# An output bias moved from GpSimd's additions into TensorE's sums in PSUM

**Trace summary.** How to read it: one execution, slowest core, us unless ns; L and a number is a source line. 1 busy time by engine, 2 the same in 40 slices (tenths; PEclk the granted TensorE clock), 3 DMA queues, 4 the chain that set the end, 5 groups by cost and what they waited for, 6 DMA issues and landing times.

```text
span 2173.3 us, 32158 instructions
## 1 busy us (share of the span) xinstructions
PE 2103.5 (97%) x10134; PEld 939.9 (43%) x10134; DVE 1779.7 (82%) x2803; ACT 1611.2 (74%) x3204; POOL 1200.7 (55%) x971
## 2 busy tenths in 40 slices
PE   8999999999999999999999999999999999989977
PEld 3444444444444444444444444444444444434422
DVE  8877887979889787887978889788897978876777
ACT  5777778787787777778777787777778787786565
POOL 0526466463755637466363764637566363765746
PEclk9999999999999999999999999999999999999988
DMA  6400001010000100001010000100001010000000
GB/s 214 151 5 28 12 20 40 1 49 11 30 30 20 40 1 31 29 20 40 1 49 11 30 30 20 33 8 30 30 20 40 1 49 11 20 20 20 20 20 20
DMA packets 15353, 68.15 MB, mean 31 GB/s; under 512 B 1952, under 2 KB 3616, under 8 KB 9936
## 3 DMA queue, kind: packets, MB, share of 16 engines
q1 hardware_dynamic: 15184, 66.10, 8.7%
HBM read 49.32 MB, written 16.78 MB: 30 GB/s over the span
## 4 chain that ended last, share of the span: by engine, by line
PE 80%; DVE 9%; issue 7%; ACT 2%; POOL 1%; DVEq 0%; ACTq 0%; POOLq 0%
PE work L1180 9%; PE work L1181 9%; PE work L1182 9%; PE work L1303 9%; PE work L1291 8%; PE work L1292 8%; PE work L1304 8%; PE acc L1180 4%; PE acc L1181 4%; PE acc L1182 4%; DVE ffn_tmp L916 3%; DVE xT_ring L809 2%; DVE zT L936 2%; PE work L1322 1%; PE acc L1239 1%
## 5 line engine op out<-in xcount | busy, mean ns | idle before, releaser
L916 DVE SCALAR_TENSOR_TENSOR ffn_tmp<-work,par,ffn_tmp 128x512 f32<-128x512 f32 x768 | 573.8, 747 | 181.3 <-PE work L1292 148.9
L1114 POOL TENSOR_TENSOR zT<-zT,tmp 128x512 f32<-128x512 f32 x416 | 553.6, 1339 | 142.8 <-ACT tmp L570 139.0
L1107 POOL TENSOR_TENSOR f_ring<-ffn_tmp,f_ring 128x512 f16<-128x512 f32 x256 | 296.9, 1160 | 464.9 <-ACT f_ring L555 464.8
L936 DVE SCALAR_TENSOR_TENSOR zT<-work,par,zT 128x512 f32<-128x512 f32 x544 | 403.8, 745 | 130.1 <-PE work L1304 128.2
L570 ACT ACTIVATE tmp<-work,par 128x512 f32<-128x512 f32 x416 | 284.4, 684 | 256.1 <-PE work L1304 255.6
L1303 PE MATMUL work<-f_ring,q 128*128 128x512 f16 x1024 | 389.7, 381 | 10.8 <-DVE ffn_tmp L916 1.7
L1291 PE MATMUL work<-nT,q 128*128 128x512 f16 x1024 | 391.4, 382 | 8.4 <-ACT tmp L533 2.0
L1292 PE MATMUL work<-nT,q 128*128 128x512 f16 x1024 | 390.3, 381 | 0.0
L1304 PE MATMUL work<-f_ring,q 128*128 128x512 f16 x1024 | 388.1, 379 | 0.0
L1180 PE MATMUL work<-xT_ring,win 128*128 128x512 f16 x992 | 376.7, 380 | 5.8 <-DVE xT_ring L809 3.6
L1181 PE MATMUL work<-xT_ring,win 128*128 128x512 f16 x992 | 376.3, 379 | 0.0
(11 more groups left out here) (109 smaller groups left out, 2804.6 us busy)
## 6 DMA issues: line engine op xcount, KB each, us to landing
xr<-x_dram SPq DMA_DIRECT2D x16, 1024.0 KB, 4.8
out_dram<-x1b SPq DMA_DIRECT2D x15, 1024.0 KB, 3.8
conv_acc<-xT_dram SPq DMA_DIRECT2D x28, 512.0 KB, 3.7
x1b<-q_dram SPq DMA_DIRECT2D x4, 1024.0 KB, 5.0
ffn_tmp<-q_dram SPq DMA_DIRECT2D x4, 1024.0 KB, 4.8
ffn_tmp<-win_dram SPq DMA_DIRECT2D x2, 1024.0 KB, 9.0
xr<-xT_dram SPq DMA_DIRECT2D x2, 512.0 KB, 5.2
x1b<-win_dram SPq DMA_DIRECT2D x2, 512.0 KB, 6.5
```

Of the source, the lines that this page charges most:

```text
L916: nc.vector.scalar_tensor_tensor(fa[:, s % 2, :], bank(c, "fc1", (s, g))[:, :], col(COL_S1 + KD * s + g), fa[:, s % 2, :], ALU.mult, ALU.a ...
L936: nc.vector.scalar_tensor_tensor(zT[:, m, :], src[:, :], scale, zT[:, m, :], ALU.mult, ALU.add).then_inc(s_zd, 1)
L1107: nc.gpsimd.tensor_tensor(f_ring[:, s % 3, 1, :], fs[:, s % 2, :], f_ring[:, s % 3, 0, :], ALU.subtract).then_inc(s_flo, 1)
L1114: nc.gpsimd.tensor_tensor(zT[:, m, :], zT[:, m, :], tmp[:, m - 2, :], ALU.add).then_inc(s_zp, 1)
```

**Starting point.**

- median of 3 runs: 2175.9 us (2175.89 to 2176.16)
- profiled execution: its time, its span: 2175.37 us, 2173.3 us
- TensorE (PE) busy: 2103.5 us, 97% of the span
- VectorE (DVE) busy: 1779.7 us, 82%
- ScalarE (ACT) busy: 1611.2 us, 74%
- GpSimd (POOL) busy: 1200.7 us, 55%
- GpSimd's bias additions: 64, 81.9 us in all
- mean granted TensorE clock: 0.989 of full speed

**Reference program.**

```python
y = jax.nn.sigmoid(z) * x_s4          # 8 x 1024 x 1024
attn = y @ W_out + b_out              # W_out 1024 x 512, b_out 512
x = _layernorm(x + attn)              # x 8 x 1024 x 512
x = _layernorm(x + _L0_ffn_ref(x, ...))
```

**Modification.** The bias row is split into a high and a low float16 part, `bias_hl`, on all partitions. `bias_one` is zero but for rows 0, 32, 64 and 96, which hold the scale of the sums in PSUM. Ahead of the output projection's first product, TensorE waits for all four banks and runs eight products of 32 rows each: for the high and then the low part, one for each token tile, in row group 32t. They start the sums (`start`), so the first projection product no longer does. `x_bias` and its semaphore go; `residual` waits for the load of `xr` instead. The raw bias now lies in a slot of `f_ring`, and VectorE prepares the rows once, in the first rounds.

```diff
-X_BIAS = {13: (0, 1), 16: (2, 3)}
...
+        bias_hl = sb("bias_hl", [P, 2, D], F16)
+        bias_one = sb("bias_one", [P, P], F16)
...
+        bout = f_ring[:, 2, :, :].rearrange("p a b -> p (a b)").bitcast(F32)
...
+            def setup_bias():
+
+                dve.wait_ge(s_pool0, 4)
+                for t in range(TT):
+                    nc.vector.memset(bias_one[32 * t:32 * t + 1, :], GATE_SCALE * W_SCALE).then_inc(s_bias, 1)
+                nc.vector.tensor_copy(bias_hl[:, 0, :], bout).then_inc(s_bias, 1)
+                dve.wait_ge(s_bias, TT + 1)
+                nc.vector.tensor_tensor(bias_hl[:, 1, :], bout, bias_hl[:, 0, :],
+                                        ALU.subtract).then_inc(s_bias, 1)
...
             def residual(c, t):
 
                 dve.wait_ge(s_o_ps, nth(c, 4, t + 1))
-                dve.wait_ge(s_xb, nth(c, 4, t + 1))
+                dve.wait_ge(s_xres_in, nth(c, 16, 16))
...
                 setup_ct()
+                setup_bias()
                 split_piece(5)
...
-            def x_bias(c, t):
-                pool.wait_ge(s_xres_in, nth(c, 16, 16))
-                nc.gpsimd.tensor_tensor(xr[:, t, :], xr[:, t, :], bout[:, :], ALU.add).then_inc(s_xb, 1)
...
-                    if R.has_m:
-                        for t in X_BIAS.get(s, ()):
-                            x_bias(R.m, t)
...
+            nc.gpsimd.memset(bias_one[:, :], 0.0).then_inc(s_pool0, 1)
...
                 y_lo(0, e)
-                if e < GATE_POOL - 1 + TT:
-                    x_bias(0, e - GATE_POOL + 1)
...
-            def out_proj(c, k, t, before):
+            def out_bias(before):
+                for t in range(TT):
+                    pe.wait_ge(*before[t])
+                for part in range(2):
+                    for t in range(TT):
+                        rows = slice(32 * t, 32 * t + 32)
+                        nc.tensor.matmul(acc_bank[t][:, :], bias_one[rows, :], bias_hl[rows, part, :],
+                                         start=part == 0, stop=False, tile_position=(32 * t, 0))
+
+            def out_proj(c, k, t):
                 if t == 0:
                     pe.wait_ge(*gated(s_yha, s_yhi, c, k))
                     pe.wait_ge(s_ylo, nth(c, 8, k + 1))
-                if k == 0 and before:
-                    pe.wait_ge(*before)
...
             def out_step(R, k, t):
-                out_proj(R.m, k, t, (s_r2, nth(R.d, 4, t + 1)) if R.has_d else (s_r, nth(R.b, 4, t + 1)))
+                if k == 0 and t == 0:
+                    out_bias([(s_r2, nth(R.d, 4, n + 1)) if R.has_d else (s_r, nth(R.b, 4, n + 1))
+                              for n in range(TT)])
+                out_proj(R.m, k, t)
...
+                    if k == 0:
+                        out_bias([(s_th, 8)] * TT)
                     for t in range(TT):
-                        out_proj(0, k, t, (s_th, 8))
+                        out_proj(0, k, t)
```

More of the change, by code:

```diff
@@ L180, in seq_block_kernel @@
         dp_sc = par[:, COL_DP:COL_DP + KE]
-        bout = sb("bout", [P, D], F32)
+        bias_hl = sb("bias_hl", [P, 2, D], F16)
+        bias_one = sb("bias_one", [P, P], F16)
         b2_sc = sb("b2_sc", [P, KD], F32)
@@ L241, in seq_block_kernel @@
         s_xres_in = sem("x_loaded")
-        s_xb = sem("x_plus_bias")
+        s_bias = sem("bias_rows_set")
         s_xp_ps = sem("xp_psum")
@@ L444, in _ @@
             for dst, src in ((a_sb[:, :, :], a_d), (selu[:, :], selu_d), (selh[:, :, :, :], selh_d),
-                             (ct_raw, ct_d), (ident[:, :], ident_d), (bout[:, :], bout_d)):
+                             (ct_raw, ct_d), (ident[:, :], ident_d), (bout, bout_d)):
                 sp.dma_start(dst, src).then_inc(s_const, 16)
@@ L1160, in _ @@
             nc.gpsimd.memset(ct3[:, :], 0.0).then_inc(s_pool0, 1)
+            nc.gpsimd.memset(bias_one[:, :], 0.0).then_inc(s_pool0, 1)
             pool.wait_ge(s_const, 16 * 7)
-            pool.wait_ge(s_pool0, 3)
+            pool.wait_ge(s_pool0, 4)
             for n in range(N_FLOAT, N_FLOAT + Q_POOL):
@@ L1373, in out_proj @@
                     pe.wait_ge(s_ylo, nth(c, 8, k + 1))
-                if k == 0 and before:
-                    pe.wait_ge(*before)
                 tok = slice(t * P, (t + 1) * P)
                 mm = three(acc_bank[t][:, :], y_ring[:, k % 3, 0, tok], y_ring[:, k % 3, 1, tok],
-                           wout[:, 0, k, :], wout[:, 1, k, :], k == 0, k == KE - 1)
+                           wout[:, 0, k, :], wout[:, 1, k, :], False, k == KE - 1)
                 if k == KE - 1:
@@ L1478, in first_rounds @@
                 pe.wait_ge(s_ct, 2)
+                pe.wait_ge(s_bias, TT + 2)
                 for e in range(3):
```

**Forecast.** TensorE was taken to bound the kernel. From 2175.9 us, 10 us for the products and 8 us for the wait were added and 2 us for the opening taken off: 2192 us, range 2182 to 2207 us.

**After the run.** Change in run time: +0.4%.

| | before | after |
|---|---|---|
| median, 6 runs each | 2175.65 us (2173.72 to 2176.16) | 2183.71 us (2181.22 to 2185.34) |
| ratio | | 1.004, 95% interval 1.003 to 1.0051 |
| span of the profiled execution | 2173.3 us | 2180.9 us |
| GpSimd busy | 1200.7 us | 1112.4 us |
| TensorE busy | 2103.5 us | 2103.2 us |

The kernel became 8.1 us slower. The added time shows as idleness.

What follows compares the result with a forecast made beforehand.

Steps and rivals of the forecast that it cites:

- The main cause of the loss: Steady rounds: TensorE, busy 128.96 us of 130 us, can hide only about 1 us of new work.
- Removing the additions gives TensorE nothing: Steady rounds: no engine ever waited for GpSimd's bias additions, so taking them out gains TensorE no time.
- The size of the products: Ahead of the output projection in each of 16 chunks: eight products cost TensorE 0.6 us, 10 us in all.
- The wait, 1.0 us less 0.4 us: Before the first output product, 14 rounds: 1.0 us stall for four banks, less 0.4 us smaller waits; 8 us in all.
- The opening: First chunk: up to 3 us back from additions between GpSimd's low parts, less about 1 us for VectorE's setup.

**Why the prediction was right in direction and range, and too high by half of the change.**

The forecast was 2192 us, between 2182 and 2207 us; measured were 2183.71 us, 8.1 us above before instead of 16 us, and only 1.7 us above the lower end of the range.

**The main cause of the loss was named rightly: TensorE, which has about 1 us of slack in a round of 131 us, got a wait and eight products ahead of the output projection.** In each of 14 rounds the trace shows TensorE's starts 1.60 us later there: it stood 1.05 us until VectorE had read the fourth bank, and the products held it for 0.55 us. 0.46 us of that came back at once, in three small waits for VectorE which TensorE no longer met. With the wait alone, and no bias computed, the kernel took 2177.7 us; with the products alone, moved to where the banks were long free, 2177.4 us; with neither, 2167.1 us, all in one set of runs in which the kernel before took 2172.6 us. So each costs about 10.5 us alone. Together they cost less than their sum, 1.08 us a round (131.57 against 130.49 us), since the products stand partly in time that the wait alone would have lost: the stall was 1.26 us with the wait alone and 1.05 us with the products behind it, and these took 0.64 us alone and 0.55 us behind the wait.

**"Removing the additions gives TensorE nothing" was the step that failed.** It was argued from the fact that no engine waited for the additions. That was true and beside the point: they cost time through what ran next to them. VectorE's subtraction for the last low part of the next chunk's x took 1.58 us beside the fourth of GpSimd's additions and 0.68 us without it, and TensorE needs its result at the head of the round. Leaving out the bias altogether made the kernel 5.6 us faster than before (ratio 0.9978, 0.9968 to 0.9987). Moving only the fourth addition a step later, with all additions kept, gave nearly the same round (130.50 us, against 130.49 us with no bias and 130.94 us before) and a ratio of 0.9966. It was one collision, 0.45 us in each of 13 heads, some 6 us, and it is most of the difference between the 16 us forecast and the 8.1 us measured.

The subtraction reads both of its inputs from SBUF. The Trainium skill ("SBUF — State Buffer", Who interferes with whom) states that such an instruction of VectorE contends with one of GpSimd that reads SBUF, and that the one that came second blocks. The traces agree: the subtraction, started during an addition, ended 0.55 us after it; where it started first, GpSimd's next addition took 1.51 us instead of 1.28 us.

**The size of the products, 0.6 us a chunk, was right by luck, from a wrong reading.** It lay between two at a time (0.86 us) and four at a time (0.43 us). The two came from sixteen instructions of the recurrence's input product that took 3.56 us in the opening, read with 591 ns for one; even so 16 x 0.591 / 3.56 is 2.7, not two. There the granted clock was 0.53 (41.40 to 45.00 us), so nearly all of that stretch was at the lower of the two levels, 1.2 GHz, after TensorE had stood idle for 3.3 us; the 591 ns were the median of all 256, nearly all at full clock, while these sixteen had a median of 1.06 us, which makes 4.8 in flight. In the trace after, at full clock, the same sixteen took 1.93 us. The products themselves took 0.55 us behind the wait and 0.64 us without it.

**The wait, 1.0 us less 0.4 us, was right**: 1.05 us less 0.46 us.

**The opening, put at 2 us to the better, gave 0.4 us by the first residual (114.13 instead of 114.51 us).** What the removed additions give is there: from GpSimd's first low part of y to the first residual took 28.70 us before (from 85.81 us) and 26.90 us after (from 87.23 us), and TensorE's waits for the low parts fell from 3.7 to 2.0 us; with only the fourth addition of the rounds moved, and those of the opening kept, the stretch took 28.44 us (85.02 to 113.46 us). But it began 1.4 us later. VectorE's preparation of the rows took 2.0 us (0.90, 0.43 and 0.69 us from 51.11 us on) instead of about 1 us; ahead of the stretch the two traces also ran at different granted clocks, so how much of the delay is the preparation's isn't shown.

Worked out from the pieces, 14 x 1.08 - 13 x 0.45 = 9.3 us, and some 1 us for the two chunks of the opening; measured 8.1 us, with an interval of 6.5 to 11.1 us. In the two profiled executions part of the gap lies near the end: between the last two heads 122.52 us passed before (from 1945.75 us) and 121.47 us after (from 1954.24 us), although one more stall lies there; the granted clock of that stretch was 0.93 before and 0.96 after.

The kernel that keeps GpSimd's additions and moves one of them a step is the fastest complete kernel here: 0.9966 of before, where the change is 1.004 and the change with its products moved behind the projection's first block 1.0023.

**What to carry to other kernels.**

Work moved from an engine with time to spare to the engine that bounds the kernel cost its whole time here, though it ran four abreast: eight products took 0.55 to 0.65 us a round, against 0.45 us that the freed engine gave back. When several banks are filled at once, look where the last of them comes free: a wait that had stood at each of four tiles moved to the first, stalled TensorE for 1.05 us and, less 0.46 us of later waits, cost 0.6 us a round. And before work is moved away because of what it may slow, look whether a neighbour takes longer beside it (one line with two durations, 0.68 and 1.58 us); shifting one instruction past it may give the whole gain.

**What the runs showed of the hardware that was not expected.**

An operation of GpSimd for which nobody waits lengthened one of VectorE's from 0.68 to 1.58 us. The waits of TensorE name VectorE for it, since that was what it waited for; only the timeline shows GpSimd.

The same sixteen instructions of TensorE, of 32 columns each and set side by side, took 3.56 us at a granted clock of 0.53 and 1.93 us at 1.00. Both times TensorE had been idle just before, for 3.34 us in the trace before and 3.41 us in the one after, so the length of this gap doesn't tell the two apart. The timeline's row for them after the change, and the windows of both traces (stretch, length, each engine's busy us and instructions, granted clock, DMA share, GB/s), before and then after:

```profile
42.24 1.93 PE L1326 MATMUL work<-xp,a_sb 128*32 128x512 f32 x16 [3.41 <-issue]
```

```profile
41.40:45.00 3.60, 3.55 (x17) 0.73 (x18) 3.60 (x4) 1.14 (x2) 0.00 (x0) 0.53 0.23 32
```

```profile
42.20:44.20 2.00, 1.96 (x17) 0.58 (x18) 2.00 (x1) 1.13 (x2) 0.00 (x0) 1.00 0.00 0
```

A row read from a stretch should be read with the clock of that stretch.
